# A second attention whose class-token V is subtracted on VectorE instead of TensorE, with its projection units in a new order

### Which function is being tuned?

```python
def _L1_attn_ref(x, Wq, Wkv, Wo, bo, rel_emb):
    q = x @ Wq
    kv = x @ Wkv
    k, v = jnp.split(kv, 2, axis=-1)
    ...
    sim = jnp.einsum('bhid,bhjd->bhij', q, k)
    ...
    sim = sim + bias
    sim = jnp.where(causal_mask, -jnp.finfo(sim.dtype).max, sim)
    attn = jax.nn.softmax(sim, axis=-1)
    out = jnp.einsum('bhij,bhjd->bhid', attn, v)
    out = out.transpose(0, 2, 1, 3).reshape(b, n, h * d)
    return out @ Wo + bo
...
h = h + _L1_attn_ref(_layernorm(h, axis=-1), L1_attn_Wq, L1_attn_Wkv, L1_attn_Wo, L1_attn_bo, L1_attn_rel_emb)
```

### What was edited?

The two `pick` matmuls of each V unit go, with `pick`, `minus`, `och` and `ocl` and their preparation. The class tokens' V (`oc`) is written to DRAM, and each image's row is read back to all 128 partitions (`vcls`, two buffers). VectorE subtracts it while it takes a V tile out of PSUM; for the first image, whose V leaves PSUM before the row has come back, it subtracts it in SBUF in step 0, and the first weighted sum waits for that. The units stand in a new order: both V tiles are now even units (2 and 4), so VectorE empties both, and they are made in steps 2 and 3 of the image ahead together with unit 5; units 6, 7 and 8 follow in step 0 and unit 9 in step 1 (in the last image in step 0).

```diff
@@ -191,6 +191,7 @@
         ybuf = nc.dram_tensor("expert_out", [SLOTS, D], F32, kind="Internal").ap()
+        class_v = nc.dram_tensor("class_v", [B, INNER], F32, kind="Internal").ap()
         bias_rev = nc.dram_tensor("bias_rev", [H1, 2 * ROWS], F32, kind="Internal").ap()
@@ -1610,12 +1611,10 @@
         oc = sb("oc", [B, INNER], scope=scope)
-        och = sb("och", [P, INNER], F32R, scope=scope)
-        ocl = sb("ocl", [P, INNER], F32R, scope=scope)
+        vcls = [sb(f"vcls_{i}", [P, INNER], scope=scope) for i in range(2)]
         oct_ = sb("oct", [P, KI, B], scope=scope)
-        minus = sb("minus", [P, B], scope=scope)
         hcb2 = xrows[1][0:B, TPB, :]
-        g = {n: sem("g_" + n) for n in "h2 h2c stat statc aggr aggrc var rstd nh minus xc xct_ps xct xctl oc_ps oc oc_zero och ocl oct_ps oct oo_ps hcb hcls".split()}
+        g = {n: sem("g_" + n) for n in "h2 h2c stat statc aggr aggrc var rstd nh xc xct_ps xct xctl oc_ps oc oc_out oct_ps oct oo_ps hcb hcls".split()}
         xn2 = [a[:, 0:TPB, :] for a in xrows]
@@ -1630,15 +1629,15 @@
         otl = [sb(f"otl_{i}", [P, KI, ROWS], F32R, scope=scope) for i in range(2)]
-        pick = [sb(f"pick_{i}", [P, P], F32R, scope=scope) for i in range(2)]
-        names = ("xn2 x2t_ps x2h x2l x2c pick qk_ps even_out odd_out s_ps smax p_done inv norm pt_ps pt_even pt_odd pv "
+        vcls_in = [sem(f"vcls_in{i}") for i in range(2)]
+        names = ("xn2 x2t_ps x2h x2l x2c v_less qk_ps even_out odd_out s_ps smax p_done inv norm pt_ps pt_even pt_odd pv "
                  "oth ot wo_ps hb h_done").split()
...
 
-        UNIT = [("q", 0), ("k", 0), ("q", 1), ("k", 1), ("v", 0), ("v", 1), ("q", 2), ("k", 2), ("q", 3), ("k", 3)]
+        UNIT = [("q", 0), ("k", 0), ("v", 0), ("q", 1), ("v", 1), ("k", 1), ("q", 2), ("k", 2), ("q", 3), ("k", 3)]
         UNITS = len(UNIT)
         HALF = UNITS // 2
-        QK_OUT = (1, 2, 4, 5)
+        QK_OUT = (1, 3, 4, 5)
         V_OUT = 3
@@ -1662,17 +1661,23 @@
             def _(sp):
+                sp.wait_ge(g["oc"], 1)
+                sp.dma_start(class_v, oc[:, :]).then_inc(g["oc_out"], 16)
+                sp.wait_ge(g["oc_out"], 16)
+                for b in range(2):
+                    sp.dma_start(vcls[b][:, :], class_v[b].partition_broadcast(P)).then_inc(vcls_in[b], 16)
                 sp.wait_ge(f["b_zero"], 1)
...
                     sp.dma_start(bias_in[row:row + 1, F:F + D], dram["L1_ffn_b2"].rearrange("(o n) -> o n", o=1)).then_inc(f["w_in"], 16)
+                for b in range(2, B):
+                    if b == 2:
+                        sp.wait_ge(s["v_less"], TPB)
+                    sp.wait_ge(s["even_out"], HALF * (b - 2) + V_OUT)
+                    sp.dma_start(vcls[b % 2][:, :], class_v[b].partition_broadcast(P)).then_inc(vcls_in[b % 2], 16)
 
...
             def _(pool):
-                def picked(slot, column):
-
-                    nc.gpsimd.tensor_copy(pick[slot][:, :], column.broadcast_to([P, P])).then_inc(s["pick"], 1)
-
                 pool.wait_ge(g["nh"], 1)
@@ -1687,8 +1692,6 @@
                 nc.gpsimd.tensor_tensor(rstdc2[:, :], varc2[:, :], nh2[0:B, 0:1], ALU.pow).then_inc(g["rstd"], 1)
-                pool.wait_ge(g["minus"], 1)
-                picked(0, minus[:, 0:1])
                 for slot in range(2):
@@ -1705,7 +1708,6 @@
                     nc.gpsimd.tensor_copy(x2l[slot][:, :, 0:1], x2ctl[:, :, bass.ds(b, 1)]).then_inc(s["x2c"], 1)
-                    picked(slot, minus[:, bass.ds(b, 1)])
 
@@ -1754,7 +1756,11 @@
                     to, of = unit_out(slot, u)
-                    nc.vector.tensor_copy(to, of).then_inc(s["even_out"], 1)
+                    if UNIT[u][0] == "v" and b:
+                        dve.wait_ge(vcls_in[slot], 16 * (b // 2 + 1))
+                        nc.vector.tensor_tensor(to, of, vcls[slot][:, :], ALU.subtract).then_inc(s["even_out"], 1)
+                    else:
+                        nc.vector.tensor_copy(to, of).then_inc(s["even_out"], 1)
 
@@ -1811,7 +1817,6 @@
                 nc.vector.memset(nh2[:, :], -0.5).then_inc(g["nh"], 1)
-                nc.vector.tensor_scalar(minus[:, :], ident[:, 0:B], -1.0, None, ALU.mult).then_inc(g["minus"], 1)
                 for t in range(TPB):
@@ -1833,14 +1838,9 @@
                 ins.then_inc(g["xctl"], 1)
-                for a in (och, ocl):
-                    nc.vector.memset(a[:, :].bitcast(F32), 0.0).then_inc(g["oc_zero"], 1)
                 nc.vector.memset(bias_in[:, :], 0.0).then_inc(f["b_zero"], 1)
...
                 even_unit(0, 0, 0)
-                dve.wait_ge(g["och"], 1)
-                dve.wait_ge(g["oc_zero"], 2)
-                low_part(nc.vector, oc[:, :], och[0:B, :], ocl[0:B, :]).then_inc(g["ocl"], 1)
                 even_unit(0, 0, 2)
@@ -1881,6 +1881,11 @@
                             scores(b + 1, 0, False)
+                        if first and c == 0:
+                            dve.wait_ge(vcls_in[0], 16)
+                            dve.wait_ge(s["even_out"], V_OUT)
+                            for t in range(TPB):
+                                nc.vector.tensor_tensor(vrow[0][:, t, :], vrow[0][:, t, :], vcls[0][:, :], ALU.subtract).then_inc(s["v_less"], 1)
                         if c:
@@ -1893,6 +1898,8 @@
                             residual(b - 1)
+                        if c == 0:
+                            even_unit(b, slot, 6)
                         if c == 2 and not last:
@@ -1901,11 +1908,8 @@
                         if c == 0:
-                            even_unit(b, slot, 6)
-                            if last:
-                                even_unit(b, slot, 8)
+                            even_unit(b, slot, 8)
                         elif c == 1 and not last:
-                            even_unit(b, slot, 8)
                             rows_low(b + 1, 1 - slot)
@@ -1967,12 +1971,11 @@
                 nc.scalar.copy(oc[:, :], bank[3][0:B, :]).then_inc(g["oc"], 1)
-                act.wait_ge(g["oc_zero"], 1)
-                high(nc.scalar, bank[3][0:B, :], och[0:B, :]).then_inc(g["och"], 1)
                 odd_unit(0, 0, 3)
...
                 exponents(0, 0, 0, True)
+                odd_unit(0, 0, 5)
                 act.wait_ge(g["oct"], 1)
@@ -1986,12 +1989,13 @@
                         if c == 0:
-                            odd_unit(b, slot, 5)
+                            odd_unit(b, slot, 7)
                         elif c > 1 and not last:
...
                         turned_odd(b, c, first)
+                        if c == 3 and not last:
+                            odd_unit(b + 1, 1 - slot, 5)
                         if c == 0:
-                            odd_unit(b, slot, 7)
                             if last:
@@ -2024,13 +2028,10 @@
                     if kind == "v":
-                        pe.wait_ge(s["pick"], b + 1)
                         at = 1 + P * m
                         for k in range(KD):
-                            product(kvbank[:, u % 2, :], both(x, slice(0, P), k, slice(at, at + P)),
-                                    both(wkv, slice(0, P), k, slice(INNER, 2 * INNER)), k == 0, False)
-                        nc.tensor.matmul(kvbank[:, u % 2, :], pick[slot][:, :], ocl[:, :], start=False, stop=False)
-                        ins = nc.tensor.matmul(kvbank[:, u % 2, :], pick[slot][:, :], och[:, :], start=False, stop=True)
+                            ins = product(kvbank[:, u % 2, :], both(x, slice(0, P), k, slice(at, at + P)),
+                                          both(wkv, slice(0, P), k, slice(INNER, 2 * INNER)), k == 0, k == KD - 1)
                     else:
@@ -2117,12 +2118,12 @@
                 ins.then_inc(g["oct_ps"], 1)
-                pe.wait_ge(g["ocl"], 1)
                 unit(0, 0, 4, True)
...
                 ins.then_inc(g["oo_ps"], 1)
+                unit(0, 0, 5, True)
 
@@ -2131,7 +2132,8 @@
                         if c == 0:
-                            unit(b, slot, 5, False)
+                            unit(b, slot, 6, False)
+                            unit(b, slot, 7, False)
                         elif c == 1 and not first:
@@ -2145,13 +2147,10 @@
                         if c == 0:
-                            unit(b, slot, 6, False)
-                            unit(b, slot, 7, False)
+                            unit(b, slot, 8, False)
                             if last:
-                                unit(b, slot, 8, False)
                                 unit(b, slot, 9, False)
                         elif c == 1 and not last:
-                            unit(b, slot, 8, False)
                             unit(b, slot, 9, False)
@@ -2160,7 +2159,9 @@
                             unit(b + 1, 1 - slot, 4, False)
+                            unit(b + 1, 1 - slot, 5, False)
                         if first and c == 0:
+                            pe.wait_ge(s["v_less"], TPB)
                             pe.wait_ge(g["hcls"], 1)
```

### Where does the old version spend its time?

How to read it: one execution, slowest core, us unless ns; L and a number is a source line. 1 busy time by engine, 2 the same in 40 slices (tenths; PEclk the granted TensorE clock), 3 DMA queues, 4 the chain that set the end, 5 groups by cost and what they waited for, 6 DMA issues and landing times. The chain is left out here.

```text
span 689.1 us, 11463 instructions
## 1 busy us (share of the span) xinstructions
PE 619.5 (90%) x3868; PEld 503.5 (73%) x3868; DVE 491.1 (71%) x1484; ACT 324.3 (47%) x747; POOL 181.3 (26%) x188
## 2 busy tenths in 40 slices
PE   1868999999869999999988999999999769999997
PEld 0426677776558999989756877877887557888785
DVE  4587887776536555545568787788777869999786
ACT  0323443442334555545425555565555626666462
POOL 2222232222405555555455211011020120030000
PEclk9968999999789999999999999999999989999999
DMA  8008600000178455454312000000000000000001
GB/s 290 15 0 278 221 2 16 16 17 32 39 243 220 131 169 165 156 170 127 116 42 68 1 1 1 1 1 3 0 2 1 0 1 1 0 17 17 30 1 61
DMA packets 33387, 46.08 MB, mean 67 GB/s; under 512 B 3858, under 2 KB 26756, under 8 KB 33208
## 3 DMA queue, kind: packets, MB, share of 16 engines
q1 hardware_dynamic: 31736, 41.23, 19.0%
q0 software_dynamic: 1600, 4.21, 1.9%
HBM read 33.80 MB, written 9.50 MB: 63 GB/s over the span
## 5 line engine op out<-in xcount | busy, mean ns | idle before, releaser
L1944 ACT ACTIVATE prob<-sx,low 128x129 f32<-128x129 f32 (+1 forms) x128 | 56.8, 446 | 42.1 <-DVE low L1767 42.1
L1438 ACT ACTIVATE hraw<-kvbank,b1t 128x324 f32<-128x324 f32 x64 | 34.1, 532 | 56.9 <-PE kvbank L230 48.6
L228 PE MATMUL vkbank<-w2h,htl 128*108 128x256 f32 x192 | 54.3, 283 | 0.0
L230 PE MATMUL vkbank<-w2h,hth 128*108 128x256 f32 x192 | 53.8, 280 | 0.0
L229 PE MATMUL vkbank<-w2l,hth 128*108 128x256 f32 x192 | 53.8, 280 | 0.0
L223 POOL TENSOR_TENSOR w1l<-w,w1h 128x2048 fp32r<-128x2048 f32 x7 | 32.3, 4615 | 69.6 <-ACT w1h L220 69.6
L1767 DVE CUSTOM_DVE_ANT_0 sx<-bank,toeplitz 128x129 f32<-128x129 f32 (+1 forms) x128 | 38.3, 356 | 16.1 <-PE bank L2050 16.1
L228 PE MATMUL kvbank<-xeh,w1l 128*128 128x324 f32 x128 | 42.9, 335 | 3.5 <-ACT hraw L1438 1.8
L2341 ACT ACTIVATE hq<-kvbank,shift 128x512 f32<-128x512 f32 x32 | 22.0, 687 | 47.1 <-PE kvbank L230 45.6
L230 PE MATMUL kvbank<-xeh,w1h 128*128 128x324 f32 x128 | 40.6, 317 | 0.0
L229 PE MATMUL kvbank<-xel,w1h 128*128 128x324 f32 x128 | 40.5, 317 | 0.0
(11 more groups left out here) (500 smaller groups left out, 1957.7 us busy)
## 6 DMA issues: line engine op xcount, KB each, us to landing
w<-in_L_ffn_W SPq DMA_DIRECT2D x16, 1024.0 KB, 8.4
xe<-expert_in SPq DMA_DIRECT2D x8, 324.0 KB
expert_in<-zrow SPq DMA_DIRECT2D x10, 256.0 KB
w<-in_x SPq DMA_DIRECT2D x2, 1024.0 KB, 7.4
xrow<-hrow SPq DMA_DIRECT2D x4, 512.0 KB
w<-in_L_ffn_w SPq DMA_DIRECT2D x2, 1024.0 KB, 8.6
out<-xrow SPq DMA_DIRECT2D x8, 256.0 KB
expert_out<-ys SPq DMA_DIRECT2D x7, 216.0 KB
```

The source lines that it names most:

```text
L228: nc.tensor.matmul(to, wl, xh, start=start, stop=False)
L230: return nc.tensor.matmul(to, wh, xh, start=False, stop=stop)
L1438: nc.scalar.activation(hraw[:, m % RING, :], kvbank[:, m % 2, 0:MT * MR], ACT.Gelu, bias=b1t[:, bass.ds(e * KF + m, 1)]).then_inc(s["gelu" ...
L1944: ins = nc.scalar.activation(prob[:, h, at:at + n], sx[i][:, at:at + n], ACT.Exp, bias=low[:, i, t:t + 1], scale=-1.0, accum_out=total[slo ...
```

### How long did it take before?

| | |
|---|---|
| time, median of 3 runs | 689.1 us (688.2 to 690.71) |
| the profiled execution's own time | 691.01 us |
| its span | 689.1 us |
| TensorE matmul busy | 619.5 us, 90% of the span |
| TensorE weight loads busy | 503.5 us, 73% |
| VectorE busy | 491.1 us, 71% |
| ScalarE busy | 324.3 us, 47% |
| GpSimd busy | 181.3 us, 26% |
| mean granted TensorE clock | 0.964 of full speed |

### What did the forecast say?

The prediction took TensorE to set the pace in the second attention. From 689.1 us it took off 6.5 and added 1, giving 683.6 us, range 680 to 688.5, with chances of 0.68 faster by over 0.5%, 0.22 within, 0.10 slower.

### Faster or slower?

Change in run time: -0.43%.

| | before | after |
|---|---|---|
| time, median | 689.9 us (688.19 to 691.16, 8 runs) | 686.57 us (685.62 to 688.44, 8 runs) |
| ratio to before | | 0.9957, 95% interval 0.9945 to 0.997 |
| span of the profiled execution | 689.1 us | 685.6 us |

A forecast was written before the change was run, and what follows sets the result against it.

The forecast's parts named there:

- the removed matmuls: In the V units: two 128x512 matmuls each, 32 in all, leave TensorE, about 7.4 us, 0.93 us per image.
- The step that failed: Second attention: TensorE, busy 171.53 of 180 us, sets the pace; work leaving it shortens the span unless another engine is awaited.
- shifted waits: Attention: the new order hides most of step 2's wait, 2.5 us in all, and adds about 0.6 us per image in step 0.
- What the prediction expected of step 2: Between transposes and weighted sum: a V unit should hide most of the wait for the copied weights, 2.5 us in all.
- The wait in step 0: Without its long V unit, the weighted sum there should wait about 0.6 us per image for VectorE's and ScalarE's copies.
- The price of an image: Attention, per image: roughly 0.8 us of gain stays, about 6 us over seven images.
- hidden waits: Step 2: most of the wait for the copied weights, 2.5 us in all, should vanish behind a V unit.
- The first image: Start of the attention: little gain, as VectorE subtracts twice in SBUF, some 1.4 us; class V should be there in time.
- The subtraction itself: Emptying V from PSUM: nearly free, 0.68 us for a copy against 0.69 us for a tensor_tensor of the same size.

### Why was the prediction wrong in size, and right in direction?

**The main cause.** The kernel became 3.3 us faster and not 5.5, because a steady image got 0.46 us shorter and not 0.8: the removed matmuls pay only where TensorE ends last, and they did so in part only. Neither half of the change is worth much alone; the gain comes from both together. The attention works each image in four steps of two heads (0 to 3), and the period of an image is the distance of the first weighted sums of two images, here the mean of images 2 to 5, in us:

| | with two more matmuls behind each V unit | without |
|---|---|---|
| old order of units | 23.94 (before) | 23.87 (matmuls left out, nothing else) |
| new order of units | 24.16 (zeros added to the change) | 23.48 (after) |

Taking the matmuls out gives 0.07 us per image in the old order and 0.68 us in the new one; the new order costs 0.22 us with them and gives 0.39 us without. In times: without the matmuls in the old order the kernel took 687.97 us (ratio 0.9989, 0.9971 to 1.0007, no clear difference), the changed kernel 686.57 us (0.9957), the changed kernel with the load put back as zeros 692.73 us (1.0045). The new order also moves the emptying of one V tile per image from ScalarE to VectorE; no run separates that from the places of the units. The subtraction does not blur the table: without it the new order has a period of 23.47 to 23.48 us too, in three images of four.

**The step that failed: that work which leaves TensorE shortens the span by its full length.** The prediction read TensorE as the engine that sets the pace, from 171.53 busy us in 180, and took the whole 0.93 us per image of the removed matmuls as gained, less waits that the new order would add. It did not ask which other work already ended together with TensorE. In steps 0 and 3, where the V units stood, ScalarE's did. In step 3 the weighted sum needs ScalarE's copy of the turned weights, which stands in ScalarE's program behind the next step's exponentials: before the change the copy ended at 455.53 us and TensorE was free at about 455.54, 4.35 us from the scores to the weighted sum. With the matmuls left out in the old order that interval stayed at 4.34 us, and the trace shows a wait of 0.44 us for the copy instead. In step 0 ScalarE empties the V tile behind such exponentials; the emptying ended 3.97 us after the scores before, 0.22 us ahead of TensorE's next unit on that bank (460.45 and 460.67), and 3.98 us after them without the matmuls, where that unit then waited 0.34 us for it. So 0.93 us of matmuls were worth 0.07 us there. In the new order they were worth 0.68 us: with the load put back as zeros, step 2 took 0.45 us more, the full length of its pair, and step 3 only 0.22, since without the pair the first weight load of the unit behind that V unit waits 0.42 us for ScalarE to empty its bank. The Trainium skill, in "Trainium Kernel Development and Optimization", section "Performance Expectations", says that matmul busy time is a bad measure of how close a kernel is to its roofline, because matmuls are pipelined. The trace agrees that it is no measure of what can be gained: matmuls of 0.40 us start 0.23 us apart, and 95% busy went with 0.86 us per image that could be taken out of TensorE in the old order without a gain.

**The new order moves work to where TensorE ends last.** This the prediction had as shifted waits only. Before the change, step 1, which holds the output projection, was the longest, 7.23 us; it gives up a unit (one tile of Q, K or V) and falls to 6.55. Step 0 loses its V unit and falls from 5.81 to 5.31, close to the 5.08 us at which ScalarE's copy ends it. Steps 2 and 3, which now hold the V units, rise to 6.02 and 5.61. There the weighted sum comes 0.39 us or more behind the end of ScalarE's copy, so TensorE ends last. What the prediction expected of step 2, that a V unit would fill the wait for the copied weights, happened: in the stretch from 365 to 545 us that wait came seven times before and twice after, and both of these lie outside the steady images.

**The wait in step 0 had the right size and the wrong place.** Foretold were about 0.6 us at the weighted sum, for the copies of the weights by VectorE and ScalarE. In the changed kernel the trace shows it one unit earlier: the transposes start at 458.99 and hold TensorE some 0.58 us (so long they took before, from 453.02 to 453.60), and unit 8 starts at 460.15, 0.6 us late, because VectorE emptied its bank only behind a normalisation of 0.73 us. With the bank emptied ahead of the normalisation, step 0 fell only from 5.31 to 5.08 us and the kernel took 685.98 us, which the intervals do not tell from 686.57: behind the wait stood the limit of ScalarE's copy.

**The price of an image.** The forecast gain was 0.8 us per image; measured were 0.46, over five images 1.7 us less than foretold. The term that was mis-sized is that of the removed matmuls, 0.93 us against 0.68; the new order by itself costs 0.22 us. Some of the miss is in the sum itself: 0.93 us out of TensorE and at most 0.36 us of hidden waits (2.5 us in seven), less 0.6 us of new wait, give about 0.7 us and not 0.8, and seven images at 0.8 are 5.6 us, where the sum took 6.5.

Luck brought the time back towards the forecast. The last image did better than the 0.8 us forecast for each: before, four units and a V unit stood in its step 0, which took 7.91 us; now only four units do and it takes 5.53, and the distance from the first weighted sum of the image before to its own fell by 2.33 us, from 25.30 to 22.97. The prediction had no such term; with 0.46 us there as elsewhere the kernel would have been some 1.9 us slower, by estimate.

**The first image.** The prediction took about 1 us of loss for it, from two subtractions in SBUF. The first weighted sum came 1.23 us later after the first scores, and the scores 0.57 us later, but the reasons differ in part. The changed kernel's timeline of all engines:

```profile
361.00 0.37 ACT L1938 COPY qk<-kvbank 128x257 f32<-128x257 f32 x1 [2.12 <-PE kvbank L231]
...
361.47 0.93 PE L2051 MATMUL bank<-qk 64*128 64x129 f32 x8 [0.51 <-issue]
...
363.76 1.29 DVE L1888 TENSOR_TENSOR vrow<-vrow,vcls 128x512 f32<-128x512 f32 x2
...
365.61 0.42 DVE L1763 COPY qk<-kvbank 128x257 f32<-128x257 f32 x1
...
366.08 0.39 PE L229 MATMUL kvbank<-x2h,w1l 128*128 128x258 f32 x1 [1.39 <-DVE qk L1763]
```

The second scores start at 361.47, against 359.79 before, right behind ScalarE's copy of the K tile that they need: K now stands behind both V units. Then the subtraction (1.29 us) puts off the emptying of unit 6, and TensorE waits 1.39 us. Without any subtraction the first weighted sum came 1.03 us earlier after the first scores, but the kernel took 687.11 us, no less: at the last weighted sum 0.29 us of it was left. In the trace 0.47 us of it went in step 2 of image 0, behind a normalisation that met GpSimd's addition, and 0.27 us in step 2 of image 3.

**The subtraction itself is free, as forecast.** VectorE takes a V tile out of PSUM in 684 ns (median of 14) with the subtraction and took 682 ns (median of 8) for a copy before; without any subtraction the changed kernel is no faster (687.11 us). The Trainium skill, "VectorE: DVE Perf Modes", section "Mode 2×_2P — use both read ports for one tensor", says that a faster mode is open only to operations with one source in SBUF, so neither a copy out of PSUM nor a tensor_tensor has it; the two equal durations agree. The class tokens' V was back from DRAM 3.0 to 3.6 us after each load was issued and was never waited for.

### What carries over to other kernels?

An engine that is 95% busy can still have almost no gain to give: for the step where work is to be taken out, find the operations that wait for several others and compare when each of these ended; where two end within a tenth of a microsecond, as they did here in step 3, count the removal as almost nothing until both are shortened. A short copy can be late because of its place in its engine's program, as the two here stood behind exponentials that they do not need. Work taken off an engine pays where that engine alone ends last, so a removal and a new order of the remaining work should be judged, and measured, together. A wait that the trace shows is worth only its distance to the next limit: 0.6 us seen, 0.23 us gained.

### What did the runs show of the hardware?

The first thing is a meeting of two engines. VectorE's normalisation of the weights, four operations that usually take 1.01 us together, took 2.03 us when it met GpSimd at work ahead of image 1's first weighted sum in the changed kernel. VectorE's timeline:

```profile
383.44 2.03 DVE L1786 TENSOR_SCALAR prob<-prob,inv 128x128 f32<-128x128 f32 x4
385.39 0.68 DVE L1761 TENSOR_TENSOR vrow<-kvbank,vcls 128x512 f32<-128x512 f32 x1
```

GpSimd's timeline:

```profile
383.99 1.32 POOL L1718 TENSOR_TENSOR xrow<-xrow,bo 128x512 f32<-128x512 f32 x1
```

TensorE's timeline behind it:

```profile
386.12 0.93 PE L2051 MATMUL bank<-qk 64*128 64x129 f32 x8 [0.84 <-DVE vrow L1761]
```

The normalisation takes 1.02 us more, GpSimd's addition lasts 1.32 us, V leaves PSUM late, and the next scores wait 0.84 us for a V tile that they don't read, since they wait for three even units at once. Where the two overlap for less, the stretch is less: in the kernel before the normalisation took 1.63 us with 0.81 us of overlap (383.34), 1.36 with 0.55 (508.38) and 1.01 with 0.13 (455.15). That fits the Trainium skill, "SBUF — State Buffer", section "SBUF: two separate sides", by which VectorE, in an operation that uses both of its read ports, and GpSimd share a pair of ports that one of them holds for a whole instruction; no run moved the addition out of the way to test it.

The other thing is the clock in image 0 of the profiled execution before. The windows view there (columns as above):

```profile
374.00:376.00 2.00, 0.38 (x4) 0.14 (x2) 1.97 (x12) 1.01 (x5) 0.00 (x0) 1.00 0.00 0
376.00:378.00 2.00, 1.65 (x8) 1.43 (x10) 1.83 (x7) 1.49 (x6) 0.00 (x0) 0.62 0.01 4
378.00:380.00 2.00, 2.00 (x14) 1.29 (x16) 1.44 (x5) 0.47 (x1) 0.31 (x2) 0.52 0.00 0
380.00:385.00 5.00, 5.00 (x39) 3.73 (x37) 3.91 (x16) 2.69 (x11) 4.16 (x7) 1.00 0.00 0
```

TensorE was busy for 0.38 of 2 us, and in the 4 us behind that its granted clock was 0.62 and 0.52, close to its lower level of 1.2 GHz; from 380 us it was back at 1.00 (2.4 GHz). In the profiled execution of the changed kernel it was 1.00 in the same two stretches. So the 0.86 us by which image 0 is shorter there (23.62 instead of 24.48 us) may be all the clock's: with the two matmuls left out in the old order the granted clock was 1.00 there too, after TensorE had been busy for 0.29 of 2 us (372 to 374 us), and image 0 took 23.09 us. How many of the timed runs before had the lower clock there is not known. The steady images, on which the periods rest, ran at 1.00 in both.
